# Last 32 steps: the stored input projection enters PSUM by ScalarE copies instead of identity products

**Profile.** The page is one execution under the profiler, slowest core; times in us unless marked ns, Lnnn a source line. Parts: engine busy times, 40 slices in busy tenths (PEclk is TensorE's granted clock), DMA queues, the critical chain, the costliest instruction groups (busy, mean ns, idle before and its releaser), DMA issues. The chain is left out here.

```text
span 2731.9 us, 40450 instructions
## 1 busy us (share of the span) xinstructions
PE 2583.7 (95%) x10904; PEld 1992.2 (73%) x10904; DVE 2386.6 (87%) x3616; ACT 2099.2 (77%) x3171; POOL 312.6 (11%) x474
## 2 busy tenths in 40 slices
PE   4769999999999999999999999999999999996994
PEld 3557777777777777777777777777777777773662
DVE  4589999999999999999999999999999999973886
ACT  2478888888888888888888888888888888862331
POOL 3400000000000000000021111111111111121000
PEclk9989999999999999999999999999999999998996
DMA  9145555555565555555555556555555665521444
GB/s 255 42 95 144 135 137 137 137 137 137 140 146 138 146 146 146 146 139 134 133 134 134 148 142 150 144 134 133 134 135 145 147 150 141 132 87 52 138 129 148
DMA packets 106915, 370.58 MB, mean 136 GB/s; under 512 B 24448, under 2 KB 57728, under 8 KB 73984
## 3 DMA queue, kind: packets, MB, share of 16 engines
q1 hardware_dynamic: 91104, 320.09, 48.8%
q0 software_dynamic: 13824, 46.15, 4.4%
q10 hardware_dynamic: 1952, 3.94, 0.5%
HBM read 315.49 MB, written 54.59 MB: 135 GB/s over the span
## 5 line engine op out<-in xcount | busy, mean ns | idle before, releaser
L934 PE MATMUL ps_o<-wh,turnd 128*128 128x257 f32 x8192 | 1848.1, 381 | 16.1 <-DVE turnd L776 16.0
L934 PEld LDWEIGHTS ps_o<-wh,turnd 128*128 128x128 f32 x8192 | 1535.5, 190 | 288.8 <-issue 47.6
L637 ACT ACTIVATE ex<-raw,small 128x512 f32<-128x512 f32 x1024 | 679.1, 712 | 166.4 <-DVE small L762 166.4
L641 ACT ACTIVATE raw<-raw,small 128x512 f32<-128x512 f32 x1024 | 678.1, 711 | 0.0
L739 DVE CUSTOM_DVE_ANT_0 raw<-t_sb,raw 128x2048 f32<-128x2048 f32 x256 | 583.7, 2281 | 94.8 <-ACT raw L627 88.1
L769 DVE TENSOR_TENSOR raw<-ex,raw 128x1024 f32<-128x1024 f32 x512 | 612.6, 1211 | 33.7 <-ACT raw L641 30.2
L627 ACT ACTIVATE raw<-raw,small 128x2048 f32<-128x2048 f32 x256 | 504.9, 1997 | 174.7 <-DMA raw<-adj 161.5
L776 DVE STREAM_TRANSPOSE turnd<-raw 128x2048 f32<-128x2048 f32 x256 | 590.1, 2305 | 2.9 <-PE ps_o L934 0.2
L955 PE MATMUL ps_g<-wih,xnT 128*128 128x512 f32 x512 | 232.5, 597 | 0.6 <-ACT xnT L652 0.6
L964 PE MATMUL ps_g<-whh,hT 128*128 128x512 f32 x512 | 230.2, 592 | 1.2 <-ACT xp L659 1.2
L955 PEld LDWEIGHTS ps_g<-wih,xnT 128*128 128x128 f32 x512 | 97.6, 191 | 98.2 <-issue 93.1
(11 more groups left out here) (182 smaller groups left out, 1769.1 us busy)
## 6 DMA issues: line engine op xcount, KB each, us to landing
raw<-adj SPq DMA_DIRECT2D x1024, 256.0 KB, 8.9
xp_dram<-xp POOLq DMA_DIRECT2D x64, 512.0 KB, 2.9
raw<-xp_dram SPq DMA_DIRECT2D x32, 512.0 KB, 3.4
wh<-x SPq DMA_DIRECT2D x32, 256.0 KB, 11.2
x_in<-x SPq DMA_DIRECT2D x64, 128.0 KB, 6.9
x_dram<-x POOLq DMA_DIRECT2D x64, 128.0 KB, 2.5
out<-wh SPq DMA_DIRECT2D x8, 1024.0 KB, 7.8
base_dram<-base POOLq DMA_DIRECT2D x32, 128.0 KB, 4.5
```

What stands on the lines that cost most here:

```text
L637: nc.scalar.activation(ex[:, h, g % 2, :], raw[:, u, g, c * W:(c + 1) * W], ACT.Exp, bias=BOUND1[u][:, g:g + 1], scale=1.0)
L641: last = nc.scalar.activation(piece, piece, ACT.Exp, bias=BOUND2[u][:, g:g + 1], scale=SLOPE)
L934: last = nc.tensor.matmul(ps_o[u][:, 0:D + 1], turnd[:, c % 2, b * P:(b + 1) * P], wh[:, c * BQ + b, 0:D + 1], start=c == 0 and b == 0, st ...
```

**Starting point.**

| what | value |
|---|---|
| time, median of 3 | 2731.78 us (2729.64 to 2733.15) |
| profiled execution, own time | 2733.56 us |
| its span | 2731.9 us |
| first and last tanh of the 512-wide gates in the last stage | start 2502.4 and 2685.2 us, 32 of them |
| stretch 2508 to 2514 us (last stage) | PE busy 6.00, DVE 4.47, ACT 2.27 us, granted TensorE clock 1.00 |
| stretch 78 to 84 us (first stage) | PE busy 4.14 of 6 us, granted TensorE clock 1.00 |
| stretch 2484 to 2490 us (just ahead of the last stage) | PE busy 1.46 of 6 us, granted TensorE clock 0.54 |

**Task.**

```python
# layer 0: x = x + gnn(layernorm(x), adj), then x = x + lstm block(layernorm(x))
def step(carry, xp):                 # xp = x_t @ W_ih.T + b_ih + b_hh, 1024 gates
    h, c = carry
    gates = xp + h @ W_hh.T          # the sum that the change touches
    i, f, g, o = jnp.split(gates, 4, axis=-1)
    c = jax.nn.sigmoid(f) * c + jax.nn.sigmoid(i) * jnp.tanh(g)
    h = jax.nn.sigmoid(o) * jnp.tanh(c)
    return ((h, c), h)
# the 8192 rows are one sequence; hidden size 256
# out = 2*h + prefix*fw + suffix*bw, where sums run over steps whose argmax logit is 1
```

**Patch.** ScalarE copies (seeds) the stored projection of step r+1 into that step's three PSUM banks during step r: the first and the third bank at the start of the step's program, the second, which both parities share, right after its tanh. The recurrent products add to what is there. The identity products remain only ahead of step 0. The load of a projection slot now waits for ScalarE's last copy out of it.

```diff
@@ -1017,6 +1017,7 @@
 
 
         x_part_mm, gates_mm, gates_tanh = sem("x_part_mm"), sem("gates_mm"), sem("gates_tanh")
+        x_seeded = sem("x_seeded")
         last_cell, last_cell_tanh, last_h = sem("last_cell"), sem("last_cell_tanh"), sem("last_h")
         last_hT_mm, last_hT, last_logit = sem("last_hT_mm"), sem("last_hT"), sem("last_logit")
         last_pick, last_part, last_out = sem("last_pick"), sem("last_part"), sem("last_out")
@@ -1051,7 +1052,7 @@
 
                 def load(r, s):
 
-                    sp.wait_ge(x_part_mm, r - (BACK - 1))
+                    sp.wait_ge(x_seeded, r - (BACK - 1))
                     sp.dma_start(xp_slot[s], xp_dram[:, bass.ds(r + OFF, 1), :].rearrange("k o g -> k (o g)")).then_inc(xp_back[s], 16)
                     sp.wait_ge(last_out, r - (BACK - 2))
                     sp.dma_start(x1_slot[s], x1_dram[:, bass.ds(r + OFF, 1), :].rearrange("k o d -> k (o d)")).then_inc(x1_back[s], 16)
@@ -1071,14 +1072,8 @@
 
                     u = s % 2
                     pe.wait_ge(xp_back[s], loads(r, s))
-                    if not isinstance(r, int) or r >= 2:
-
-                        pe.wait_ge(gates_tanh, 3 * r - 3)
-                    for j, (bank, (lo, hi)) in enumerate(zip(banks[u], parts)):
-                        if j == 1 and not (isinstance(r, int) and r == 0):
-
-                            pe.wait_ge(gates_tanh, 3 * r - 1)
-                        last = nc.tensor.matmul(bank[:, 0:hi - lo], ident[:, :], xp_slot[s][:, lo:hi], start=True, stop=False)
+                    for bank, (lo, hi) in zip(banks[u], parts):
+                        last = nc.tensor.matmul(bank[:, 0:hi - lo], ident[:, :], xp_slot[s][:, lo:hi], start=True, stop=True)
                     last.then_inc(x_part_mm, 1)
 
                 def h_part(r, u, first):
@@ -1086,7 +1081,8 @@
                         for k in range(KD):
                             if not first and lo == 0:
                                 pe.wait_ge(last_hT, 2 * r - 1 + k)
-                            last = nc.tensor.matmul(bank[:, 0:hi - lo], hT_slot[1 - u][:, k, :], whh[:, k, lo:hi], start=False, stop=k == KD - 1)
+                            last = nc.tensor.matmul(bank[:, 0:hi - lo], hT_slot[1 - u][:, k, :], whh[:, k, lo:hi], start=False, stop=k == KD - 1,
+                                                    skip_group_check=True)
                         last.then_inc(gates_mm, 1)
 
                 def logits(r, u):
@@ -1099,8 +1095,6 @@
                 def body(r, s, first, final):
                     u = s % 2
                     h_part(r, u, first)
-                    if not final:
-                        x_part(r + 1, (s + 1) % BACK)
                     for k in range(KD):
                         pe.wait_ge(last_h, 2 * r + (k + 1))
                         nc.tensor.transpose(turned_of[k][:, 0:P], h_slot[u][:, k * P:(k + 1) * P], ident[:, :]).then_inc(last_hT_mm, 1)
@@ -1116,9 +1110,24 @@
             def _(act):
                 def body(r, s, first, final):
                     u = s % 2
+                    ahead = (s + 1) % BACK
+
+                    def seed(j):
+
+                        lo, hi = parts[j]
+                        return nc.scalar.copy(banks[1 - u][j][:, 0:hi - lo], xp_slot[ahead][:, lo:hi])
+
+                    if not final:
+                        act.wait_ge(xp_back[ahead], loads(r + 1, ahead))
+                        seed(0)
+                        seed(2)
                     for j, (lo, hi) in enumerate(parts):
                         act.wait_ge(gates_mm, 3 * r + (j + 1))
                         nc.scalar.activation(xp[:, lo:hi], banks[u][j][:, 0:hi - lo], ACT.Tanh).then_inc(gates_tanh, 1)
+                        if j == 1 and not final:
+
+                            act.wait_ge(gates_tanh, 3 * r + 2)
+                            seed(1).then_inc(x_seeded, 1)
                     for k in range(KD):
                         act.wait_ge(last_cell, 4 * r + (k + 3))
                         nc.scalar.activation(w1[:, k * P:(k + 1) * P], c2[:, k * P:(k + 1) * P], ACT.Tanh,
@@ -1126,6 +1135,8 @@
                     for k in range(KD):
                         act.wait_ge(last_hT_mm, 2 * r + (k + 1))
                         nc.scalar.copy(hT_slot[u][:, k, :], turned_of[k][:, 0:P]).then_inc(last_hT, 1)
+                act.wait_ge(x_part_mm, 1)
+                act.sem_inc(x_seeded, 1)
                 steps(act, body)
 
             @block.vector
```

**Forecast.** The prediction took each last-stage step as one chain around four engines, with TensorE on it without a gap. 31 x (0.40 - 0.03) = 11.5 us off 2731.8 gave 2720.3 us, range 2715.5 to 2727.

**After the run.** Change in run time: -0.36%.

| | before | after |
|---|---|---|
| time, median | 2731.05 us (2729.64 to 2733.15, 6 runs) | 2720.62 us (2718.09 to 2724.28, 6 runs) |
| ratio | | 0.9964, 95% interval 0.9953 to 0.9975 |
| profiled execution, own time / span | 2733.56 / 2731.9 us | 2718.09 / 2716.5 us |
| 32 tanh of the wide part, first to last start | 2502.4 to 2685.2 us | 2498.7 to 2669.7 us |
| one step of the last stage | 182.8 / 31 = 5.90 us | 171.0 / 31 = 5.52 us |

The kernel is faster by 0.36%, some 10 us. The stage alone gained 182.8 - 171.0 = 11.8 us.

A forecast was written before the change was run, and what follows sets the result against it.

The forecast's parts named there:

- The step without such products as a measure: Last stage: steps 0 to 30 become like step 31, state to copy 0.71 instead of 1.15 us, at most 0.44 us a step.
- The part kept by the logit products: Between transposes and next recurrent products: small logit products may keep some of the 0.44 us a step, so 0.40 is taken.
- The copies on ScalarE: Copies before the first tanh fit into idle time; the one before the third may cost up to 0.05 us a step.
- VectorE as the next bound: Ahead of its first cell operation VectorE idles some 0.55 us in a typical step, absorbing 0.40 but hardly more.
- The clock: Last stage: TensorE idling over 1 us a step might halve the granted clock, giving some 2825 us; held unlikely.

**Why the prediction was right.**

The prediction was 2720.3 us, in a range of 2715.5 to 2727; measured were 2720.62 us against 2731.05.

**The main cause.** TensorE works its products off in the order of its program, and 1.7 us of identity products for the next step stood between a step's recurrent products and its transposes, from 2680.83 to 2682.55 in the next-to-last step. The lines of the kernel before:

```profile
2679.30 0.60 ACT L1121 ACTIVATE xp<-ps_g 128x512 f32<-128x512 f32 x1 [1.91 <-PE ps_g L1089]
...
2680.83 1.02 PE L1081 MATMUL ps_g<-raw,ident 128*128 128x512 f32 x2
...
2682.55 0.27 PE L1106 MATMUL ps_h<-ident,turnd 128*128 128x128 f32 x1
...
2685.20 0.60 ACT L1121 ACTIVATE xp<-ps_g 128x512 f32<-128x512 f32 x1 [1.91 <-PE ps_g L1089]
```

The first transpose, which the whole chain waits for, started 2682.55 - 2681.71 = 0.84 us after the first state half (at 2681.71); in the changed kernel it is 2600.81 - 2600.46 = 0.35 us. Before the change it thus came 0.49 us late, so there was room for only about 1.2 us of the products, and ScalarE's copy of the transpose was 0.44 us late. Without the products the distance from the first state half to ScalarE's copy fell from 1.15 to 0.71 us. Products of the old size put back at the old place, their results unused and all else as changed, gave 5.90 us a step and 2727.67 us against 2729.07, ratio 0.9996: the whole gain was gone. With half of them back (the 256-wide parts) the step stayed at 5.51 us and the ratio at 0.9953, because they end 0.20 us before the transposes can start; the old waits of products and loads were back in that run too, so the gain does not come from those. The Trainium skill ("TensorE: Matmul & The Clock Gate", Step-by-step: what each phase is for) says that matmuls stay in program order and only weight loads are pulled ahead; these runs agree, as merely moving the identity products behind the transposes changed the step from 5.90 to 7.21 us.

**The step without such products as a measure.** It was forecast that the last step of the stage, which had no identity products behind it, shows what all others would become, 0.71 us from state to copy. It held to the hundredth, 0.71 or 0.72 us in all 32 steps.

**The part kept by the logit products.** Forecast: of 0.44 us a step some 0.04 stays with the small products that stand behind the transposes. From the copy to the next wide tanh (that of the 512-wide part of the gates) it is 2.39 us after, 2.34 before (2685.20 - 2682.86), so 0.05 us was kept. The first weight load of the recurrent products starts at 2601.53, 0.09 us after the end of the copy that it needs (2601.44); before it was 0.04 us (2683.17 after 2683.13). That the logit products are what keeps it is not shown by a run that moved them, but the first step of the stage has none, and there it is 2.34 us in the changed kernel. A further part was in no term of the sum: in the six steps at which the program's loop turns it is 2.44 to 2.48 us, some 0.06 us more. In the kernel before no step shows such a lengthening.

**The copies on ScalarE.** Forecast: the first two are free, the one between the second and third tanh costs up to 0.05 us, 0.03 in the sum. The trace shows no cost: from the wide tanh to the state it is 2.41 us before (2681.71 - 2679.30) and 2.41 after (2600.46 - 2598.05). This term was mis-sized, by 0.03 us a step. The sum was 0.37 us a step; measured were 182.8 - 171.0 = 11.8 us in 31 steps, 0.38. The copies cost 0.03 us less than was forecast, the logit products kept 0.01 us more, and the loop's turns were not counted. That the gap held little more than one copy is shown by a second one of the same size: 0.10 us more a step, 3 us over the stage in the trace, too little to be seen in the times (ratio 0.9966).

**How good the number is.** That the median of 2720.62 us lies 0.3 us from the forecast is in part luck. The forecast started from 2731.8 us, the six runs of the kernel before have a median of 2731.05, and those of the changed kernel spread over 6 us. The medians differ by 10.4 us; the step, 0.38 us shorter where 0.37 was forecast, is the better test.

**VectorE as the next bound.** Forecast: it idles 0.55 us ahead of its first cell operation and can take in 0.40. It idles 0.20 us there now, so little more can be taken off this way before VectorE's wait is used up; no run tried it.

**The clock.** The way to a slower kernel was a granted clock at its lower level, as TensorE now idles over 1 us a step. It stayed at 1.00 with TensorE busy 4.94 of 6 us. The price set on it, 3 us a step, is too small by its own numbers: recurrent products of 3.7 us that double in time add 3.7 us, so some 2846 us and not 2825. No run shows it.

**What the medians do not show.** The profiled executions differ by 15.5 us. Of that 11.8 lies in the 31 steps. 2.3 us lies ahead of the stage, whose first product starts at 2493.58 instead of 2495.84, where nothing was changed; in the traces of the four other variants that product starts between 2489.78 and 2493.44, so this part varies by some 6 us. 1.4 us lies between that product and the first wide tanh, 5.14 instead of 6.55 us: the clock rose from the 1.2 to the 2.4 GHz level sooner after the first product (mean granted clock 0.72 over the 5.14 us, 0.56 over the 6.55 us). That part varies between runs: it is 6.42, 6.42 and 6.57 us in three variants whose TensorE program is the changed kernel's up to there, and 6.09 us in one with the program of the kernel before. So it is not put down to the change.

**What to carry to other kernels.**

In a recurrent chain, look for work that an in-order engine does ahead of a critical operation although nothing needs it yet, and compare its length with the gap it stands in: only what sticks out of the gap costs, here some 0.5 of 1.7 us, and removing half of the work can bring all of the gain. A boundary step that lacks the work is a measurement already in the trace. Work moved to another engine is free as long as it sits inside a wait of that engine, and the wait has to be measured at that place, not as the engine's average idle share.

**What the runs showed of the hardware.**

ScalarE operations of 256 columns and 0.38 us that do not depend on each other start 0.31 us apart (in the run with a second copy the copies at 2600.93 and 2601.24 and the third tanh at 2601.55), so the price of one more is less than the duration in its row. The Trainium skill ("ScalarE: Activation LUTs", What ACT_TABLE_LOAD costs) gives an overlap of about 93 ns for back-to-back activations; here it is less, 0.38 - 0.31 = 0.07 us.

The copies into PSUM take as long as a tanh of the same shape out of it: 594 against 597 ns for 512 columns, 377 against 384 ns for 256.

When TensorE's first transpose waits for the state, ScalarE's copy of it starts 0.36 us after the transpose (2600.81 to 2601.17); when it comes out of a full queue, 0.31 us after (2682.55 to 2682.86). So 0.49 us of a queue removed gave 0.44 us.

Recurrent products issued without the `start` flag added to the values that ScalarE's copies had put into the banks, in 31 steps; products of earlier steps or stages had written these banks before.
